# One head at a time: the maxima and exponentials of an attention stage interleaved with the copies of turned probabilities, on one core

## The chip, the cores and the metric

The kernel runs on one core of one Trainium2 chip. The metric is the device time of one execution in microseconds (us). Before the change it is 9375.8 us, the median of three runs (9374.69 to 9380.69).

## The reference

A batch of 16 sequences of 512 tokens with 1024 features passes through one block of two parts, all in float32:

```python
x = x + xattn(layernorm(x), ctx, ctx, Wc, bc)   # ctx: (16, 512, 256)
x = x + ffn(layernorm(x), gate_kernel, gate_proj, up_proj, down_proj)
...
# xattn: 16 query heads of 64 in 4 groups; a group of 4 heads shares its keys and its values
scores = einsum('bghsd,bgtd->bghst', qh, kh) * scale
out = einsum('bghsd...', softmax(scores) @ vh) @ Wc.T + bc
# ffn: 32 experts, the best 8 per token
w, chosen = top_k(softmax(x2d @ gate_kernel), 8); w = w / sum(w)
expert_out = (silu(rows @ gate_proj[e]) * (rows @ up_proj[e])) @ down_proj[e]
output = sum over the 8 of w * expert_out
```

## The kernel before

The kernel has four stages: a setup, the attention stage, a small stage that makes a schedule of expert tiles, and the expert stage. The change is in the attention stage alone.

The attention stage goes over 64 tiles of 128 tokens, four to a sequence. The position of a tile in its sequence is called s (0 to 3). The tiles of the first and of the last sequence are written out; those of the 14 sequences between them are one hardware loop, whose body holds four tiles (`all_tiles`, with `Fori`, L250). Each engine has an instruction stream of its own and its own copy of that loop, so it branches back 13 times.

A tile has 16 steps, one for each head h. The order on each engine is written by hand, and engines meet through semaphores alone; an instruction that waits holds up everything behind it on its engine. Per head:

- TensorE multiplies queries and keys (`scores`, L794) for two heads at once, an even and an odd one, into two banks of PSUM. This happens in each odd step h, for the heads h+3 and h+4 (`AHEAD` is 3; 16 to 19 are the heads 0 to 3 of the next tile). `scores` first waits until the exponentials of all earlier heads are done (`exp_ready`), since they still read these two banks. So in step 3 the scores of heads 6 and 7 wait for the exponential of head 5.
- VectorE takes the negated row maximum (`maximum`, L586), ScalarE the exponential with its row sum (`exponent`, L473).
- TensorE turns the probabilities of head h (`transpose_probs`, L810). The result is copied out of PSUM (`copy_probs`), for three heads of four by ScalarE (L481) and for the second of each group by VectorE (L601).
- TensorE multiplies them with the values (`values`, L833), a group of four heads at a time, and, in even steps, does a piece of six matmuls of the output projection of the tile before (`project`, L852).

Beside this run, at steps set by a table of numbers:

- the output of a group is scaled by VectorE (`normalise_out`, L610), split into a high part by ScalarE (`split_out_hi`, L490) and a low part by VectorE (`split_out_lo`, L615; it waits for the high part);
- the next tile's rows are brought to mean 0 and variance 1 (statistics on VectorE L566 in steps 1 and 2, `normalise1` L444 on ScalarE), split (`queries_hi` L451 on ScalarE) and turned on TensorE (L769);
- the tile two back is normalised for the router (`normalise2`, L496, on ScalarE), its rows are turned on TensorE in steps 4 and 5 (`transpose_xn2`, L868, which waits for `normalise2`) and multiplied in step 6 (`router`, L874);
- the residual sum and its statistics for the tile before are on VectorE (`residual` L626, `statistics2`), the choice of experts for the tile two back too (`choose`, `mark`, `choice` L659), and the table entries for the tile three back (`take_ranks`, `place`, `enter`);
- at s = 0 and s = 3 the keys are turned on TensorE (L778), split by ScalarE (`keys_hi`, L466) and VectorE (`keys_lo`, L581).

The order inside a step is that of the statements in each engine's `tile(t)`.

Of the kernel before, what the change touches and what calls it, by code (L numbers as in the profile page):

```python
# [56 lines left out]
def moe_block(nc, x, ctx_in, Wc, bc, gate_w, gate_proj, up_proj, down_proj, out):  # L57
# [36 lines left out]
    with top:  # L94
# [13 lines left out]
        with attention_mem:  # L108
# [106 lines left out]
            INVERT = {4 * g + 2: g for g in range(G)}  # L215
            OUT_NORM = {0: (1, 2), 4: (1, 3), 8: (0, 0), 12: (0, 1)}
            DVE_HEAD = 1
            VALUE_CHUNKS = {1: (0, 1), 3: (2, 3)}

            PROJECT = {h: (1, h // GROUP_HEADS // 2, h % 8, h % 8 + 2) for h in range(0, H, 2)}  # L220
            NEXT_STATS, NEXT_FACTORS, NEXT_NORM, NEXT_SPLIT, NEXT_QUERIES, NEXT_BIAS = (1, 2), 2, 6, 8, (10, 11, 12, 13), 8
            RESIDUAL, STATS2 = (8, 15), (11, 15)
            FACTORS2, NORM2, TRANSPOSE2, ROUTER, CHOOSE, MARK, TOP_EXP = 0, 2, (4, 5), 6, 7, (11, 13), 8
            RANKS, TAKE_RANKS, PLACE, ENTER = 1, 2, 3, 5
# [215 lines left out]
            def _(act):  # L440
# [27 lines left out]
                def exponent(i, h):  # L468
                    act.wait_ge(max_ready, H * i + h + 1)
                    wait(act, pt_done, H * i + h - 3)  # L470
                    if h % GROUP_HEADS == 0:
                        wait(act, inverse_ready, G * (i - 1) + h // GROUP_HEADS + 1)
                    act.activation(probs[h % 4][:, :], S_BANK[h % 2][:, :], ACT.Exp, bias=neg_max[:, h:h + 1],  # L473
                                   accum_out=row_sum[:, h:h + 1]).then_inc(exp_ready, 1)
# [37 lines left out]
                def tile(t):  # L512
                    i = t.i
                    for h in range(H):
                        if h % GROUP_HEADS != DVE_HEAD:
                            copy_probs(i, h)
                        if h % 2:
                            for ahead in (h + AHEAD, h + AHEAD + 1):
                                if ahead < H:
                                    exponent(i, ahead)  # L520
                                elif t.next:
                                    exponent(i + 1, ahead - H)
                        if h in OUT_NORM and (t.back1 or not OUT_NORM[h][0]):
                            split_out_hi(i - OUT_NORM[h][0], OUT_NORM[h][1])
                        for b, g in groups_at(t, h, VALUES):
# [22 lines left out]
                for n in range(4):  # L548
                    copy_queries(0, 0, n)
                for h in range(AHEAD + 1):  # L550
                    exponent(0, h)
# [11 lines left out]
            def _(dve):  # L563
# [128 lines left out]
                def tile(t):  # L692
                    i = t.i
                    for h in range(H):
                        if h % 2:
                            for ahead in (h + AHEAD, h + AHEAD + 1):
                                if ahead < H:
                                    maximum(i, ahead)
                                elif t.next:
                                    maximum(i + 1, ahead - H)  # L700
                        if h in OUT_NORM and (t.back1 or not OUT_NORM[h][0]):
                            normalise_out(i - OUT_NORM[h][0], OUT_NORM[h][1])
                        if t.back1 and h == RESIDUAL[0]:
# [3 lines left out]
                        if h % GROUP_HEADS == DVE_HEAD:  # L707
                            copy_probs(i, h)
                        if h - 1 in OUT_NORM and (t.back1 or not OUT_NORM[h - 1][0]):
                            split_out_lo(i - OUT_NORM[h - 1][0], OUT_NORM[h - 1][1])  # L710
                        for b, g in groups_at(t, h - 1, KEYS):
                            keys_lo(b, g)
# [25 lines left out]
                for g in range(2):  # L738
                    keys_lo(0, g)
                for h in range(AHEAD + 1):  # L740
                    maximum(0, h)
# [942 lines left out]
```

## Time and profile before

| What | Value |
| --- | --- |
| median of three runs | 9375.8 us |
| the profiled execution's own time | 9380.69 us |
| its span, first to last instruction | 9378.8 us |
| TensorE busy over the span | 9127.3 us (97%) |
| VectorE busy | 6316.0 us (67%) |
| ScalarE busy | 4154.0 us (44%) |
| GpSimd busy | 5272.6 us (56%) |
| mean granted TensorE clock | 0.991 |

A row of the timeline gives the start of an instruction in us from the start of the span, its duration, engine, line of the kernel, operation and tiles; in brackets stands how long the engine was idle ahead of it and what ended that. Rows of the same kind that follow each other are merged (x2). Busy times of TensorE are those of overlapping matmuls, so its busy share says little of how tightly they follow each other; the distances between starts say more. A row of windows gives the stretch, its length, the busy time and number of instructions of PE (TensorE's matmuls), PEld (its weight loads), DVE (VectorE), ACT (ScalarE) and POOL (GpSimd), then TensorE's granted clock as a share, the share of the DMA engines and GB/s. On ScalarE and VectorE an instruction's start may lie a tenth of a microsecond ahead of the end of the one before it.

### The profile page before, as it was taken

How to read it: one execution, taken by the hardware profiler on the slowest of the kernel's cores; microseconds unless marked ns; L12 is line 12 of the kernel's file. 1: busy time of each engine (PE TensorE's matmuls, PEld its weight loads, DVE VectorE, ACT ScalarE, POOL GpSimd, SP SyncE). 2: the span in 40 equal slices, each digit the busy share in tenths (PEclk: the TensorE clock that was granted, in tenths of full speed). 3: DMA queues.
4: the chain of work that ended last, by engine and by line, in shares of the span. 5: the costliest groups of instructions: out<-in, count | busy, mean ns of one | idle time of the engine just before them, and what ended most of it. 6: DMA issues, size and time to landing. Idle time of an engine off the chain costs nothing.

```text
span 9378.8 us, 175738 instructions
## 1 busy us (share of the span) xinstructions
PE 9127.3 (97%) x47664; PEld 7348.5 (78%) x47665; DVE 6316.0 (67%) x9152; ACT 4154.0 (44%) x6947; POOL 5272.6 (56%) x4825
## 2 busy tenths in 40 slices
PE   8999999999959999999999999999999999999999
PEld 5666666666647888888888888888888888888888
DVE  5666666666646767777666677677777677766676
ACT  5666666666633333343333333333333333333333
POOL 2444444444446656666555666566666556656564
PEclk9999999999979999999999999999999999999999
DMA  2121212112124545555444455455555455544554
GB/s 96 57 60 59 62 55 63 54 58 64 52 63 107 118 107 118 116 131 127 109 108 110 111 132 116 107 114 114 117 116 128 104 125 113 116 107 111 127 114 82
DMA packets 787086, 926.19 MB, mean 99 GB/s; under 512 B 403473, under 2 KB 600081, under 8 KB 786578
## 3 DMA queue, kind: packets, MB, share of 16 engines
q0 software_dynamic: 209920, 604.72, 29.5%
q1 hardware_dynamic: 430866, 165.82, 7.2%
q10 hardware_dynamic: 145920, 151.01, 5.0%
q8 instruction: 186, 3.05, 0.1%
q14 instruction: 194, 1.59, 0.1%
HBM read 1076.32 MB, written 376.45 MB: 155 GB/s over the span
## 4 chain that ended last, share of the span: by engine, by line
PE 67%; issue 1%; DVE 1%; ACTq 1%; ACT 0%; POOL 0%; DMA 0%; DVEq 0%; SPq 0%; POOLq 0%
PE bank L1593 44%; PE bank L1616 23%; DVE xT_lo L1501 0%; ACTq L1395 0%; ACTq L1387 0%; ACT xT_hi L1408 0%; POOL xg L1341 0%; DVE rows_out L1531 0%; ACTq L1385 0%; DMA entry_in<-slot_table 0%; DVE xT L1496 0%; DMA xg<-xn_rows,gather_row 0%; DVE h_lo L1524 0%; DVE h L1519 0%; DVE gu_lo L1507 0%
## 5 line engine op out<-in xcount | busy, mean ns | idle before, releaser
L1341 POOL DMA_INDIRECT xg<-xn_rows,gather_row x2304 | 2961.7, 1285 | 1823.0 <-PE bank L1593 1338.9
L1593 PE MATMUL bank<-xT_hi,gu_hi 128*128 128x512 f32 (+2 forms) x6912 | 2556.6, 370 | 118.5 <-DVE xT_lo L1501 113.1
L1593 PE MATMUL bank<-xT_lo,gu_hi 128*128 128x512 f32 (+2 forms) x6912 | 2543.1, 368 | 0.0
L1593 PE MATMUL bank<-xT_hi,gu_lo 128*128 128x512 f32 (+2 forms) x6912 | 2542.9, 368 | 0.0
L1426 ACT ACTIVATE gated<-bank 128x512 f32<-128x512 f32 x432 | 258.6, 599 | 3021.4 <-PE bank L1593 3003.5
L1593 PEld LDWEIGHTS bank<-xT_hi,gu_hi 128*128 128x128 f32 x6912 | 1299.1, 188 | 305.0 <-issue 89.8
L1353 POOL DMA_INDIRECT out_rows<-rows_out,entry_now x576 | 1109.7, 1927 | 700.8 <-DVE rows_out L1531 411.0
L1593 PEld LDWEIGHTS bank<-xT_lo,gu_hi 128*128 128x128 f32 x6912 | 1299.7, 188 | 158.0
L1593 PEld LDWEIGHTS bank<-xT_hi,gu_lo 128*128 128x128 f32 x6912 | 1299.0, 188 | 158.4
L1496 DVE STREAM_TRANSPOSE xT<-xg 128x512 f32<-128x512 f32 x1152 | 1283.9, 1156 | 12.2 <-DMA xg<-xn_rows,gather_row 12.2
L1616 PE MATMUL bank<-d_hi,h_hi 128*128 128x512 f32 x3162 | 1244.8, 394 | 18.9 <-DVE h_lo L1524 8.8
L1616 PE MATMUL bank<-d_hi,h_lo 128*128 128x512 f32 x3162 | 1234.1, 390 | 0.0
L1616 PE MATMUL bank<-d_lo,h_hi 128*128 128x512 f32 x3162 | 1233.2, 390 | 0.0
L586 DVE TENSOR_REDUCE neg_max<-bank 128x1 f32<-128x512 f32 x1024 | 657.8, 684 | 782.4 <-PE bank L794 782.4
L1507 DVE TENSOR_TENSOR gu_lo<-gu_raw,gu_hi 128x2048 fp32r<-128x2048 f32 x432 | 973.8, 2285 | 153.6 <-ACT gu_hi L1415 153.6
L1519 DVE TENSOR_TENSOR h<-bank,gated 128x512 f32<-128x512 f32 x432 | 297.3, 688 | 1071.1 <-ACT gated L1426 1064.1
L407 POOL DMA_INDIRECT slot_table<-entry,slot_i x512 | 506.4, 989 | 724.3 <-ACT pT L481 577.9
L1415 ACT ACTIVATE gu_hi<-gu_raw 128x2048 fp32r<-128x2048 f32 x432 | 809.4, 1909 | 59.7 <-DMA gu_raw<-in_L_ffn_up_proj 59.7
L1531 DVE TENSOR_SCALAR rows_out<-bank,entry_now 128x512 f32<-128x512 f32 x576 | 430.8, 748 | 575.6 <-PE bank L1616 575.6
L1408 ACT ACTIVATE xT_hi<-xT 128x512 fp32r<-128x512 f32 x1152 | 673.6, 623 | 310.9 <-issue 287.7
L1501 DVE TENSOR_TENSOR xT_lo<-xT,xT_hi 128x512 fp32r<-128x512 f32 x1152 | 751.2, 684 | 84.1 <-ACT xT_hi L1408 84.1
L473 ACT ACTIVATE probs<-bank,neg_max 128x512 f32<-128x512 f32 x1024 | 692.3, 683 | 238.2 <-DVE neg_max L586 238.1
(158 smaller groups left out, 12330.6 us busy)
## 6 DMA issues: line engine op xcount, KB each, us to landing
d_raw<-in_L_ffn_down_proj ACTq DMA_DIRECT2D x144, 1536.0 KB
gu_raw<-in_L_ffn_gate_proj ACTq DMA_DIRECT2D x145, 1024.0 KB
gu_raw<-in_L_ffn_up_proj ACTq DMA_DIRECT2D x145, 1024.0 KB
gu_raw<-in_L_ffn_gate_proj ACTq DMA_DIRECT2D x145, 512.0 KB
gu_raw<-in_L_ffn_up_proj ACTq DMA_DIRECT2D x145, 512.0 KB
xg<-xn_rows,gather_row POOLq DMA_INDIRECT x2304
x_t<-in_x SPq DMA_DIRECT2D x64, 512.0 KB, 4.7
inv_wide<-inverse_sums SPq DMA_DIRECT2D x512, 64.0 KB
```

The costliest lines, as they stand in the source:

```text
L407: pool.indirect_dma_start(out=table, out_offset=bass.IndirectOffsetOnAxis(ap=slot_i[:, k:k + 1], axis=0), in_=entry[:, k, :], in_offset=No ...
L473: act.activation(probs[h % 4][:, :], S_BANK[h % 2][:, :], ACT.Exp, bias=neg_max[:, h:h + 1], accum_out=row_sum[:, h:h + 1]).then_inc(exp_r ...
L586: dve.tensor_reduce(neg_max[:, h:h + 1], S_BANK[h % 2][:, :], AX.X, ALU.max, negate=True).then_inc(max_ready, 1)
L1341: pool.indirect_dma_start(out=xg[:, m, :], out_offset=None, in_=quarter_rows, in_offset=bass.IndirectOffsetOnAxis(ap=gather_row[:, m:m + 1 ...
L1353: pool.indirect_dma_start(out=out, out_offset=bass.IndirectOffsetOnAxis(ap=entry_now[:, q, 0:1], axis=0), in_=rows_out[:, q, :], in_offset ...
L1408: act.activation(xT_hi[:, c, :], xT[:, c, :], ACT.Copy).then_inc(xt_hi, 1)
L1415: act.activation(gu_hi[:, :, :, cols], gu_raw[:, :, :, cols].rearrange("p n c m -> p c n m"), ACT.Copy).then_inc(guhi_ready, 1)
L1496: dve.transpose(xT[:, :, 2 * pair * QUAD:2 * (pair + 1) * QUAD].rearrange("p c (m r) -> p m c r", r=QUAD), xg[:, 2 * pair:2 * pair + 2, :] ...
L1501: dve.tensor_tensor(xT_lo[:, c, :], xT[:, c, :], xT_hi[:, c, :].bitcast(F32), ALU.subtract).then_inc(xt_lo, 1)
L1507: dve.tensor_tensor(gu_lo[:, :, :, cols], gu_raw[:, :, :, cols].rearrange("p n c m -> p c n m"), gu_hi[:, :, :, cols].bitcast(F32), ALU.su ...
L1593: last = nc.tensor.matmul(bank[:, 0:cols], w[:, c, n, j * P:(j + 1) * P], v[:, c, 0:cols], start=(c == 0 and w is gu_hi and v is xT_hi), s ...
L1616: last = nc.tensor.matmul(D_BANK[q][n][:, 0:cols], v[:, k, q * P:(q + 1) * P], w[:, k, n * 512:n * 512 + cols], start=(k == ks[0] == 0 and ...
```

## The change

In every step, VectorE and ScalarE now handle exactly one head: step h does the maximum and the exponential of head h+3. Before, each odd step did those of heads h+3 and h+4 back to back, and even steps none. TensorE's order is the same in both kernels, two heads of scores per odd step.

`normalise_out` moves behind `copy_probs` in its step, `split_out_hi` moves from the step of `normalise_out` to the step after it, `keys_lo` moves from the step after the turned keys to the same step, `normalise2` from step 2 to step 3, and the split of the next queries (`queries_hi` on ScalarE, `queries_lo` on GpSimd) from step 8 to step 7.

```diff
+            OUT_SPLIT = {h + 1: back_group for h, back_group in OUT_NORM.items()}
...
-            NEXT_STATS, NEXT_FACTORS, NEXT_NORM, NEXT_SPLIT, NEXT_QUERIES, NEXT_BIAS = (1, 2), 2, 6, 8, (10, 11, 12, 13), 8
+            NEXT_STATS, NEXT_FACTORS, NEXT_NORM, NEXT_SPLIT, NEXT_QUERIES, NEXT_BIAS = (1, 2), 2, 6, 7, (10, 11, 12, 13), 8
...
-            FACTORS2, NORM2, TRANSPOSE2, ROUTER, CHOOSE, MARK, TOP_EXP = 0, 2, (4, 5), 6, 7, (11, 13), 8
+            FACTORS2, NORM2, TRANSPOSE2, ROUTER, CHOOSE, MARK, TOP_EXP = 0, 3, (4, 5), 6, 7, (11, 13), 8
...
@@ ScalarE, tile(t)
                         if h % GROUP_HEADS != DVE_HEAD:
                             copy_probs(i, h)
-                        if h % 2:
-                            for ahead in (h + AHEAD, h + AHEAD + 1):
-                                if ahead < H:
-                                    exponent(i, ahead)
-                                elif t.next:
-                                    exponent(i + 1, ahead - H)
-                        if h in OUT_NORM and (t.back1 or not OUT_NORM[h][0]):
-                            split_out_hi(i - OUT_NORM[h][0], OUT_NORM[h][1])
+                        if h + AHEAD < H:
+                            exponent(i, h + AHEAD)
+                        elif t.next:
+                            exponent(i + 1, h + AHEAD - H)
+                        if h in OUT_SPLIT and (t.back1 or not OUT_SPLIT[h][0]):
+                            split_out_hi(i - OUT_SPLIT[h][0], OUT_SPLIT[h][1])
...
@@ VectorE, tile(t)
-                        if h % 2:
-                            for ahead in (h + AHEAD, h + AHEAD + 1):
-                                if ahead < H:
-                                    maximum(i, ahead)
-                                elif t.next:
-                                    maximum(i + 1, ahead - H)
-                        if h in OUT_NORM and (t.back1 or not OUT_NORM[h][0]):
-                            normalise_out(i - OUT_NORM[h][0], OUT_NORM[h][1])
+                        if h + AHEAD < H:
+                            maximum(i, h + AHEAD)
+                        elif t.next:
+                            maximum(i + 1, h + AHEAD - H)
...
-                        if h - 1 in OUT_NORM and (t.back1 or not OUT_NORM[h - 1][0]):
-                            split_out_lo(i - OUT_NORM[h - 1][0], OUT_NORM[h - 1][1])
-                        for b, g in groups_at(t, h - 1, KEYS):
+                        if h in OUT_NORM and (t.back1 or not OUT_NORM[h][0]):
+                            normalise_out(i - OUT_NORM[h][0], OUT_NORM[h][1])
+                        if h in OUT_SPLIT and (t.back1 or not OUT_SPLIT[h][0]):
+                            split_out_lo(i - OUT_SPLIT[h][0], OUT_SPLIT[h][1])
+                        for b, g in groups_at(t, h, KEYS):
                             keys_lo(b, g)
```

Ahead of the first tile, both engines now prepare heads 0 to 2 instead of 0 to 3.

VectorE in the first steps of a tile (here the last tile of the first sequence), before. `neg_max<-bank0` is the maximum of an even head, `<-bank1` of an odd one, `pT` the copy of turned probabilities, `oT_lo` the low split, `bn1` the statistics of the next tile's rows, `row_inv` and `inv_turned` the inverse row sums:

```order
L586 TENSOR_REDUCE neg_max<-bank0 128x1
L586 TENSOR_REDUCE neg_max<-bank1 128x1
L601 COPY pT0<-bank3 128x4x128
L615 TENSOR_TENSOR oT_lo<-o_norm,oT_hi 128x256
L566 BN_STATS bn1<-x_t3 128x6
L592 RECIPROCAL row_inv<-row_sum 128x4
L595 STREAM_TRANSPOSE inv_turned0<-row_inv 128x32
L566 BN_STATS bn1<-x_t3 128x6
L570 BN_AGGR mv1<-bn1 128x2
```

The same place of VectorE after the change:

```order
L585 TENSOR_REDUCE neg_max<-bank0 128x1
L600 COPY pT0<-bank3 128x4x128
L614 TENSOR_TENSOR oT_lo<-o_norm,oT_hi 128x256
L565 BN_STATS bn1<-x_t3 128x6
L585 TENSOR_REDUCE neg_max<-bank1 128x1
L591 RECIPROCAL row_inv<-row_sum 128x4
L594 STREAM_TRANSPOSE inv_turned0<-row_inv 128x32
L565 BN_STATS bn1<-x_t3 128x6
L569 BN_AGGR mv1<-bn1 128x2
```

The maximum of the odd head (head 5) stands behind a copy, the low split and a piece of statistics, where it stood right behind that of head 4.

ScalarE from the exponential of head 5 (`probs1`) to the first copy for the router (`xn2T`), before:

```order
L473 ACTIVATE probs1,row_sum<-bank1,neg_max 128x512
L481 ACTIVATE pT0<-bank2 128x4x128
L496 ACTIVATE xn2<-x2,ln2 128x1024
L481 ACTIVATE pT0<-bank3 128x4x128
L473 ACTIVATE probs2,row_sum<-bank0,neg_max 128x512
L473 ACTIVATE probs3,row_sum<-bank1,neg_max 128x512
L481 ACTIVATE pT1<-bank2 128x4x128
L490 ACTIVATE oT_hi<-o_norm 128x256
L503 ACTIVATE xn2T<-bank7 128x512
```

The same place of ScalarE after the change:

```order
L482 ACTIVATE pT0<-bank2 128x4x128
L474 ACTIVATE probs1,row_sum<-bank1,neg_max 128x512
L482 ACTIVATE pT0<-bank3 128x4x128
L474 ACTIVATE probs2,row_sum<-bank0,neg_max 128x512
L497 ACTIVATE xn2<-x2,ln2 128x1024
L482 ACTIVATE pT1<-bank2 128x4x128
L474 ACTIVATE probs3,row_sum<-bank1,neg_max 128x512
L504 ACTIVATE xn2T<-bank7 128x512
```

The exponential of head 5 stands behind the copy of head 2, and `xn2` (`normalise2`) behind the copy of head 3 and the exponential of head 6.

VectorE at the end of the loop body and past its branch, before. The two rows behind the branch are those of the last sequence; the loop body begins with the same instructions:

```order
L586 TENSOR_REDUCE neg_max<-bank0 128x1
L586 TENSOR_REDUCE neg_max<-bank1 128x1
L580 REGISTER_ALU
L581 TENSOR_TENSOR kT_lo<-bank5,kT_hi 128x512
L626 TENSOR_TENSOR x2<-bank7,x_t2 128x512
L566 BN_STATS bn2<-x2 128x6
L570 BN_AGGR mv2<-bn2 128x2
L250 REGISTER_ALU
L250 COMPARE_AND_BRANCH
L610 TENSOR_TENSOR o_norm<-bank4,inv_wide0 128x256
L586 TENSOR_REDUCE neg_max<-bank0 128x1
```

The same place of VectorE after the change:

```order
L580 TENSOR_TENSOR kT_lo<-bank5,kT_hi 128x512
L584 REGISTER_ALU
L585 TENSOR_REDUCE neg_max<-bank0 128x1
L625 TENSOR_TENSOR x2<-bank7,x_t2 128x512
L565 BN_STATS bn2<-x2 128x6
L569 BN_AGGR mv2<-bn2 128x2
L251 REGISTER_ALU
L251 COMPARE_AND_BRANCH
L585 TENSOR_REDUCE neg_max<-bank1 128x1
L609 TENSOR_TENSOR o_norm<-bank4,inv_wide0 128x256
```

The maximum of head 3 of the next tile now stands behind the branch, where it stood ahead of it.

## Rows read from the trace of the kernel before

**Rows 1.** Windows: the attention stage (columns explained under the table above).

```profile
100.00:2700.00 2600.00, 2552.40 (x16929) 1720.26 (x16928) 1635.60 (x3803) 1663.87 (x3812) 1150.40 (x1857) 1.00 0.20 58
```

**Rows 2.** Timeline of TensorE, one tile (s = 3), from its step 1.

```profile
1499.19 0.49 PE L794 MATMUL bank<-kT_hi,qT 64*128 64x512 f32 x2
...
1503.72 0.50 PE L794 MATMUL bank<-kT_hi,qT 64*128 64x512 f32 x2
...
1506.71 0.60 PE L868 MATMUL bank<-ident,xn 128*128 128x128 f32 x4
...
1515.86 0.50 PE L794 MATMUL bank<-kT_hi,qT 64*128 64x512 f32 x2
...
1516.77 0.65 PE L810 MATMUL bank<-ident,probs 128*128 128x128 f32 x4
...
1520.36 0.50 PE L794 MATMUL bank<-kT_hi,qT 64*128 64x512 f32 x2
...
1530.70 0.50 PE L794 MATMUL bank<-kT_hi,qT 64*128 64x512 f32 x2
```

**Rows 3.** Timeline of VectorE, the same tile, steps 1 and 13.

```profile
1500.19 1.29 DVE L586 TENSOR_REDUCE neg_max<-bank 128x1 f32<-128x512 f32 x2 [1.09 <-PE bank L794]
...
1501.99 0.42 DVE L615 TENSOR_TENSOR oT_lo<-o_norm,oT_hi 128x256 fp32r<-128x256 f32 x1
1502.32 0.69 DVE L566 BATCH_NORM_STATS2 bn<-x_t 128x6 f32<-128x512 f32 x1
...
1533.84 0.61 DVE L659 TENSOR_REDUCE chosen<-hot 128x32 bf16<-128x256 f32 x1
```

**Rows 4.** Timeline of ScalarE, the same tile.

```profile
1500.91 0.69 ACT L473 ACTIVATE probs<-bank,neg_max 128x512 f32<-128x512 f32 x1 [1.29 <-DVE neg_max L586]
...
1501.59 0.68 ACT L473 ACTIVATE probs<-bank,neg_max 128x512 f32<-128x512 f32 x1
...
1503.73 1.24 ACT L496 ACTIVATE xn<-x,ln 128x1024 f32<-128x1024 f32 x1 [0.70 <-POOL ln L380]
...
1517.46 0.60 ACT L481 ACTIVATE pT<-bank 128x512 f32<-128x512 f32 x1 [3.42 <-PE bank L810]
1517.95 0.68 ACT L473 ACTIVATE probs<-bank,neg_max 128x512 f32<-128x512 f32 x1
...
1521.10 1.04 ACT L451 ACTIVATE xq<-xn 128x1024 fp32r<-128x1024 f32 x1
```

**Rows 5.** Timeline of the first tile, where scores wait for an exponential.

```profile
77.33 0.70 ACT L473 ACTIVATE probs<-bank,neg_max 128x512 f32<-128x512 f32 x1
...
78.27 0.50 PE L794 MATMUL bank<-kT_hi,qT 64*128 64x512 f32 x2 [0.69 <-ACT probs L473]
```

**Rows 6.** Timeline at a branch back: VectorE, then TensorE.

```profile
1536.96 1.29 DVE L586 TENSOR_REDUCE neg_max<-bank 128x1 f32<-128x512 f32 x2 [2.09 <-PE bank L794]
...
1540.32 0.21 DVE L570 BATCH_NORM_AGGREGATE mv<-bn 128x2 f32<-128x12 f32 x1 [0.15 <-DVE bn L566]
1546.07 0.42 DVE L610 TENSOR_TENSOR o_norm<-bank,inv_wide 128x256 f32<-128x256 f32 x1 [5.54 <-issue]
...
1535.96 0.50 PE L794 MATMUL bank<-kT_hi,qT 64*128 64x512 f32 x2
...
1541.89 0.49 PE L794 MATMUL bank<-kT_hi,qT 64*128 64x512 f32 x2
```

**Rows 7.** Waits of VectorE and TensorE, 100 to 2700 us (total, times, longest).

```profile
DVE o_norm L610 <- issue: 64.6, 14, 6.1
...
PE bank L874 <- ACT xn2T L503: 15.3, 59, 0.3
PE bank L778 <- DVE o_norm L610: 11.6, 9, 2.1
```

**Rows 8.** Windows behind two branches back: TensorE's clock low, and not.

```profile
384.40:387.85 3.45, 3.33 (x10) 2.57 (x10) 3.02 (x8) 3.35 (x9) 0.00 (x0) 0.51 0.01 2
1546.60:1550.05 3.45, 3.34 (x20) 2.35 (x20) 3.05 (x8) 3.42 (x9) 0.00 (x0) 1.00 0.00 0
```

More of the change, by code:

```diff
@@ L549, in _ @@
                     copy_queries(0, 0, n)
-                for h in range(AHEAD + 1):
+                for h in range(AHEAD):
                     exponent(0, h)
@@ L739, in _ @@
                     keys_lo(0, g)
-                for h in range(AHEAD + 1):
+                for h in range(AHEAD):
                     maximum(0, h)
```

## The prediction, made before the changed kernel had run

> **What bounds the kernel now.** First the stage: only attention is touched. The windows show it from 100 to 2700 us with TensorE busy 2552.4 of 2600 us at full clock, VectorE 63% and ScalarE 64% [rows 1]. Overlapping matmuls can hide short stalls in such a share, so next I read TensorE's timeline for distances between starts. From one pair of scores to the next it takes 4.53 us (steps 1 to 3), 4.50 us (7 to 9) and, with the turning of keys at s = 3, 5.26 us (13 to 15) [rows 2, 6], with no wait named in between. Then the waits, for what could be won: TensorE waits 15.3 us for the copy ahead of the router and 11.6 us for `normalise_out` ahead of the turned keys, and once per branch back of its own [rows 7, 6]: 5.93 us from scores to scores where 4.5 is usual. So TensorE is the bound, almost without holes, and the change doesn't touch its order. It can win little; it can lose in every tile wherever an exponential, a maximum or `normalise2` comes later than TensorE's fixed order needs it.
>
> **Distances for the sum.** A maximum starts 1.00 us after its scores (1499.19 to 1500.19) [rows 2, 3]. The exponential starts 0.72 after the maximum (1500.19 to 1500.91), ScalarE's next instruction 0.68 after that [rows 3, 4]. The next scores start 0.94 after the exponential that they wait for [rows 5]: the only place where the trace shows them waiting is the first tile. Turned probabilities start 0.91 after scores, their copy on ScalarE 0.69 later (1516.77 to 1517.46), an exponential behind the copy 0.49 later [rows 2, 4]. All below is counted from the start of the pair of scores just before.
>
> **Step 3, the scores of heads 6 and 7 (wait for the exponential of head 5).** Now VectorE does maxima 4 and 5 together, so the exponential of 5 starts at 1501.59, 2.13 us ahead of those scores; 0.94 is needed [rows 2, 4]. Changed, maximum 5 stands behind copy, low split and statistics. The high split now comes after exponential 4 on ScalarE (1.72 + 0.68 = 2.40, done at about 2.82 as it is 0.42 long like the low one), the low split on VectorE follows at 2.86, statistics 0.33 later at 3.19 (the distance of 1501.99 to 1502.32), maximum 5 about 0.60 later at 3.79, exponential 4.51, scores 5.45. Against 4.53 that is 0.92 late.
>
> **Step 4, the turned rows of the router's input.** They start 2.99 after the scores of step 3 (1503.72 to 1506.71) and need `normalise2`, which now runs from 1503.73 to 1504.97, 1.7 us early [rows 2, 4]. Changed, it stands behind copy 3 (0.91 + 0.69 = 1.60) and exponential 6 (2.09): it starts at 2.77, ends at 4.01, the matmuls follow at 4.06. That is 1.07 late. The wait covers what copy 4 and exponential 7 would cost behind it, so step 5 costs nothing more.
>
> **Step 9, the scores of heads 12 and 13 (wait for exponential 11).** Copy 7 at 1.60, exponential 10 at 2.09, then `queries_hi`, moved here, at 2.77. It takes 1.04, of which the next may overlap 0.11 [rows 4]: copy 8 at 3.70, exponential 11 at 4.19, scores 5.13. Against 4.50: 0.63. GpSimd's half, moved too, only delays scatters behind it, which nobody in this stage waits for soon.
>
> **Step 15, heads 18 and 19.** High split at 2.40, low split 2.86, `choice` 3.19 and 0.61 long [rows 3], maximum 17 about 3.70, exponential 4.42, scores 5.36. At s = 3 these come at 5.26 already [rows 2, 6]: 0.10. Elsewhere, without the turned keys of about 0.36, at 4.90: 0.46.
>
> **From tile to tile.** Maximum 3 of the next tile moves behind residual and statistics. The last of these, the aggregate, now starts at 4.36 (1535.96 to 1540.32) behind two maxima and the low keys [rows 6]; with one maximum and no low keys, some 0.6 us each, at 3.16. Maximum 3 starts at 3.31, exponential 4.03, scores 4.97 against 4.5: 0.47.
>
> **At s = 0** step 3 has 0.36 more cover (0.56 left), but the low keys now wait on VectorE inside step 2 for the high keys behind exponential 5 (5.19 to 5.80). Behind them stand the ranks and the second statistics, about 1.5 us. Maximum 6 starts at 7.95, 2.50 after its scores; exponential 3.22, `normalise2` 3.90 to 5.14, turned rows 5.19: 2.20 late.
>
> **The branch back.** VectorE stands still after its branch: 5.54 us in the row, and 64.6 us over the stage for 13 branches, 4.97 each [rows 6, 7]. Now the first instruction behind it is `normalise_out`, wanted two steps later, and costs TensorE only the 11.6 us. Changed, it is maximum 3, on which the scores of step 1 hang: 3.16 + 0.21 + 4.97 = 8.34, exponential 9.06, scores 10.0. Against 5.93: 4.07 late, 53 us for 13. The 11.6 us go. The Trainium skill, "Runtime: NRT & Kernel Launch", section "Instruction fetch mechanics", says that a taken branch out of the fetched window forces a fetch before execution goes on; by that rule the stall stays whatever stands ahead of the branch, and nothing in the sum changes.
>
> **The clock.** In front of these scores TensorE idles over 5 us. Behind one idle of about 2 us at a branch back, the clock was granted at 0.51 (1.2 GHz) for 3.45 us, and 10 matmuls started where 20 do in the same stretch behind another [rows 8]. That costs between 0 (no drop) and half of 3.45, 1.7 us; I take 1.0, 13 us in all.
>
> **The sum.** A sequence: s = 0: 0.56 + 2.20 + 0.63 + 0.46 = 3.85. s = 1 and 2: 0.92 + 1.07 + 0.63 + 0.46 = 3.08 each. s = 3: 0.92 + 1.07 + 0.63 + 0.10 = 2.72. Three joints between its tiles, 1.41. Together 14.1 us; 16 sequences, of which the first lacks its back half and the last its front, count as 15.5: 219 us. With 53 at the branches, 1 for the two plain joints of sequences, 13 for the clock, less 12: 274 us. The profiled execution took 9380.7 us, so 9655 us; the median of the runs is 5 us below it, so 9650 us. Gains: for the edits that only bring a copy or a split nearer I count nothing, as TensorE doesn't wait for these.
>
> Both ends: the latency of 0.94 and the guessed 1.5 and 0.6 us may each be off by 0.2 where they enter. Four places a tile at 0.2 are 0.8 us, 50 us over the stage, and the clock adds 13 down or 9 up: 9580 to 9720 for this case alone.
>
> **Rivals.**
> - *Only the branch costs.* If ScalarE's and VectorE's slack absorbs the steps (they are idle over a third of the time [rows 1]), what is left is 53 + 13 - 12 = 54 us: 9430 us. Against it: a wait in order is not absorbed by idle time that lies elsewhere. 6 in 100.
> - *The clock falls in every sequence or tile.* The wait of 2.20 at s = 0 is as long as the one that dropped the clock; the four others of a tile are shorter but close together. If the clock fell once a tile, 64 times 1.0 to 1.7 us come on top, 64 to 109 us: 9710 to 9760 us. Against it: other waits before the turned keys, up to 2.1 us, nearly all left the stage at full clock [rows 1, 7]. 14 in 100. The Trainium skill, "TensorE: Matmul & The Clock Gate", section "A second HAM failure mode: psum-queue depth-cycling", says that frequent short idles between groups of matmuls can make the clock swing; by that rule this rival would be the likeliest case.
> - *Faster: the copies come sooner.* In even steps ScalarE now copies turned probabilities ahead of the odd exponential, 0.68 us earlier. If TensorE's gaps of some 0.3 us between kinds of matmul were waits for such a copy, it would win up to that in 8 steps a tile; at a tenth of a microsecond each, 51 us over 64 tiles, with 27 us of the two named waits: 9300 us. It decides only if the exponentials aren't late, that is if the scores need less than 0.3 us after an exponential rather than 0.94. Against it: the gaps are alike where the copy is long done. 4 in 100.
> - *Nothing:* the slack is larger than read and the branch's stall is hidden: 9376 us. 4 in 100.
>
> My case has 72 in 100. A measurement of this kernel can tell about 0.2% from no change: faster 0.04, same 0.04, slower 0.92. The range reaches from a half-absorbed sum, 9540, to the lower end of the clock's rival, 9730.
>
> **What would show it.** In the profile after: waits of the scores (L791) for exponentials and of the turned router rows (L865) for `xn2`, of which before has next to none; a tile at s = 1 or 2 longer by 3 to 3.6 us; the last instruction before VectorE's stall an aggregate, the first after it a maximum, and TensorE idle over 5 us there, 13 times, with the clock at 0.5 behind it; the expert stage unchanged. I'm wrong if the tiles at s = 1 and 2 keep their length, or if the waits lie at other steps than 3, 4, 9, 15 and the joint.

## The result, and the profile after

| | before | after |
|---|---|---|
| median of the runs (4 each, same chip) | 9378.24 us | 9766.96 us |
| lowest to highest | 9374.69 to 9385.11 | 9765.42 to 9777.83 |
| ratio, 95% interval | | 1.0416 (1.0398 to 1.0434) |
| profiled execution, span | 9380.7, 9378.8 us | 9771.55, 9769.4 us |

The change makes the kernel 4.2% slower, 389 us. The forecast was 9650 us with a range up to 9730: the direction and most of the waits were right, but 117 us are missing from it, and the time lies outside the range.

The windows of the kernel after, for the stretch that [rows 1] shows of before (start and end, length, then busy time with the count of PE, PEld, VectorE, ScalarE and GpSimd, granted clock, DMA share, GB/s). Behind it stand two short windows: the same place of two neighbouring tiles.

```profile
100.00:2700.00 2600.00, 2298.58 (x14748) 1524.41 (x14750) 1497.60 (x3316) 1482.05 (x3333) 978.36 (x1620) 0.98 0.18 51
1078.50:1081.90 3.40, 3.39 (x27) 2.29 (x28) 2.36 (x5) 1.91 (x5) 0.70 (x1) 1.00 0.02 1
1125.10:1128.51 3.41, 3.41 (x19) 1.94 (x17) 2.31 (x4) 1.75 (x4) 0.36 (x1) 0.50 0.10 28
```

TensorE is busy 2298.58 of 2600 us where it was 2552.4. The clock is no longer at 1.00: in the second short window it was granted at 0.50 (1.2 GHz), and 19 matmul records started where the tile before has 27.

The waits of the kernel after, all of attention from 100 to 3080 us (who waited, for whom, then us in all, times, longest):

```profile
PE bank L791 <- ACT probs L474: 233.9, 288, 2.1
PE bank L865 <- ACT xn L497: 70.3, 62, 2.1
PE bank L871 <- ACT xn2T L504: 11.7, 47, 0.3
DVE neg_max L585 <- issue: 42.8, 13, 3.4
```

The scores (L791) now wait 288 times for an exponential, the router's turned rows (L865) once a tile for `normalise2` (the view names its output `xn`). Before had neither to speak of [rows 7]. The wait of the turned keys for `normalise_out`, 11.6 us in [rows 7], is gone. VectorE's stall behind the branch has become 3.3 us on average (42.8 by 13), from 4.97 [rows 7].

To see where those waits lie I measured the distance from one start of TensorE to the next, step by step, in 60 tiles (15 sequences), in both traces. The forecast of each place is multiplied out for the same 60 tiles:

| place | forecast per tile | measured per tile | forecast, 60 tiles | measured, 60 tiles |
|---|---|---|---|---|
| step 3, scores 6 and 7 | 0.92 (s = 0: 0.56) | 0.79 (0.14) | 50 us | 37.6 us |
| step 4, router's turned rows | 1.07 (s = 0: 2.20) | 1.05 (2.09) | 81 | 78.4 |
| step 9, scores 12 and 13 | 0.63 | 0.53 | 38 | 31.8 |
| **step 11, scores 14 and 15** | **not in the sum** | **1.91 (s = 3: 1.45)** | **0** | **107.5** |
| step 15, scores 18 and 19 | 0.46 (s = 3: 0.10) | 0.63 (0.18) | 22 | 31.3 |
| joints and branches, scores 4 and 5 | 0.47 (branch 4.07) | 0.32 (branch about 2.0) | 75 | 40.6 |
| turned keys, router's copy | gain | gain | -12 | -19.0 |
| clock | 13 drops of 1.0 | 38 drops of about 1.5 | 13 | 59 |

The row of joints and branches counts only the time just ahead of the scores, outside stretches at low clock. From scores to scores, as the forecast counted a branch, the 13 branches took 6.01 us on average before and take 8.29 us now, 2.28 us more each.

The measured column adds to 367 us. Another 16.5 us are lost ahead of it, in the first tiles, and some 5 us lie outside both, which makes 389. One row of the table stands out: step 11.

**What happens there.** TensorE's starts of scores in a tile at s = 2 of the kernel after, steps 9 and 11 (start, us, engine, line, operation, in brackets the idle time before it and its releaser):

```profile
1071.82 0.50 PE L791 MATMUL bank<-kT_hi,qT 64*128 64x512 f32 x2 [0.45 <-ACT probs L474]
...
1078.51 0.50 PE L791 MATMUL bank<-kT_hi,qT 64*128 64x512 f32 x2 [1.84 <-ACT probs L474]
```

6.69 us from scores to scores, and 1.84 us of idle TensorE ahead of the second. It waits for the exponential of head 13, and that for its maximum. VectorE, ScalarE and GpSimd between the two:

```profile
1072.82 0.69 DVE L585 TENSOR_REDUCE neg_max<-bank 128x1 f32<-128x512 f32 x1 [1.66 <-PE bank L791]
1073.42 0.68 DVE L600 COPY pT<-bank 128x512 f32<-128x512 f32 x1
1074.65 2.39 DVE L614 TENSOR_TENSOR oT_lo<-o_norm,oT_hi 128x256 fp32r<-128x256 f32 x1 [0.55 <-ACT oT_hi L491]
1076.97 0.68 DVE L585 TENSOR_REDUCE neg_max<-bank 128x1 f32<-128x512 f32 x1
...
1074.22 0.41 ACT L491 ACTIVATE oT_hi<-o_norm 128x256 fp32r<-128x256 f32 x1
1077.68 0.69 ACT L474 ACTIVATE probs<-bank,neg_max 128x512 f32<-128x512 f32 x1 [2.07 <-DVE neg_max L585]
...
1074.35 2.40 POOL L396 TENSOR_TENSOR x_t<-x_t,bias_row 128x1024 f32<-128x1024 f32 x1
```

The low split (`oT_lo`) starts 2.83 us after the scores, where the forecast's way of counting has it at 2.86. But it lasts 2.39 us, not 0.42. GpSimd had begun to add the bias row (`x_t<-x_t,bias_row`) 0.30 us earlier, and the low split ends 0.29 us after GpSimd does. Maximum 13, which the change put behind this split, comes 2 us late, and exponential 13 and scores 14 after it.

This collision was there before, and could have been read. The low split's durations over the whole of attention (ns, shortest, median, longest), before and after:

```profile
L615 DVE TENSOR_TENSOR oT_lo<-o_norm,oT_hi x256: 411/415/1897, 81.0 to 2701.2; 128x256 fp32r<-128x256 f32 x128
```

```profile
L614 DVE TENSOR_TENSOR oT_lo<-o_norm,oT_hi x256: 412/426/2393, 87.5 to 3087.1; 128x256 fp32r<-128x256 f32 x128
```

The medians agree, and hide it. In each trace 63 of the 256 are longer than 0.6 us, one a tile. The place in the tile of [rows 2 to 4], before:

```profile
1521.35 1.29 DVE L586 TENSOR_REDUCE neg_max<-bank 128x1 f32<-128x512 f32 x2 [0.98 <-PE bank L794]
1522.56 0.68 DVE L601 COPY pT<-bank 128x512 f32<-128x512 f32 x1
1523.16 1.83 DVE L615 TENSOR_TENSOR oT_lo<-o_norm,oT_hi 128x256 fp32r<-128x256 f32 x1
...
1522.32 2.38 POOL L390 TENSOR_TENSOR xq<-xn,xq 128x1024 fp32r<-128x1024 f32 x1 [2.40 <-ACT xq L451]
```

Here too the split ends 0.29 us after GpSimd's instruction. But maxima 12 and 13 (the `x2`) both stood ahead of it, and nobody waited. The Trainium skill, "SBUF — State Buffer", section "🔬 SBUF: two separate sides", says that a VectorE instruction with two operands in SBUF and a GpSimd instruction that reads SBUF shut each other out, and that the second to issue waits until the first is done. The trace agrees: `o_norm` and `oT_hi` both lie in SBUF, and each of the 63 long splits of after ends 0.28 to 0.29 us behind GpSimd's addition. Not all are 2.39 us long: they start 0.30 to 1.60 us into the addition, and the later the start, the shorter the split (1.05 us at the shortest).

### The profile page after: what moved, and what is told of

Read it like the earlier page. It is cut to its first block, busy times and chain, and to the rows that moved or that the text cites. A ratio compares the mean times of both kernels' runs of the same rounds, so it can differ in the third digit from the quotient of the medians.

```text
span 9769.4 us, 175724 instructions
## 1 busy us (share of the span) xinstructions
PE 9218.2 (94%) x47664; PEld 7383.6 (76%) x47665; DVE 6401.2 (66%) x9152; ACT 4185.8 (43%) x6947; POOL 5238.8 (54%) x4825
## 4 chain that ended last, share of the span: by engine, by line
PE 63%; DVE 1%; issue 1%; ACTq 1%; ACT 0%; POOL 0%; DMA 0%; DVEq 0%; SPq 0%; POOLq 0%
PE bank L1590 42%; PE bank L1613 21%; DVE xT_lo L1498 0%; ACTq L1392 0%; ACTq L1384 0%; ACT xT_hi L1405 0%; POOL xg L1338 0%; DVE rows_out L1528 0%; DVE gu_lo L1504 0%; ACTq L1382 0%; DVE xT L1493 0%; DVE h L1516 0%; DVE h_lo L1521 0%; DVE h_hi L1519 0%; DMA entry_in<-slot_table 0%
## 5 line engine op out<-in xcount | busy, mean ns | idle before, releaser
L585 DVE TENSOR_REDUCE neg_max<-bank 128x1 f32<-128x512 f32 x1024 | 699.0, 683 | 961.6 <-PE bank L791 905.2
```

The lines of the kernel that those rows point to most:

```text
L585: dve.tensor_reduce(neg_max[:, h:h + 1], S_BANK[h % 2][:, :], AX.X, ALU.max, negate=True).then_inc(max_ready, 1)
```

## The experiments

My theory after the trace: the steps of the forecast hold, and the rest is maximum 13 behind a low split that GpSimd's addition stretches, with the clock drops that such idle time brings. The rival: the waits are one tangle on three engines, so that taking one away lets another appear. Times are medians; each ratio is against runs of the kernel before on the same chip.

### Step 11: take the collision away, or the maximum out from behind it

The bias addition four steps later, all else as after:

```diff
-            ... NEXT_QUERIES, NEXT_BIAS = (1, 2), 2, 6, 7, (10, 11, 12, 13), 8
+            ... NEXT_QUERIES, NEXT_BIAS = (1, 2), 2, 6, 7, (10, 11, 12, 13), 12
```

> The changed kernel with one number changed: GpSimd adds the bias (`add_bias`, 2.4 us) in step 12 instead of step 8. Theory (GpSimd blocks VectorE's low split): in the changed kernel the low split of step 9 takes 2.39 us instead of 0.42 because it starts 0.3 us after `add_bias`, and the maximum of head 13 stands behind it. With the bias moved, the low split takes 0.42 us again, the waits of TensorE in step 11 (107.5 us over 60 tiles) go, and with them most of the drops of the clock: 9767 - 108 - about 45 = about 9615 us. Rival (handshake): the low split is late because it waits for ScalarE's high split; then nothing changes, 9767 us.

Measured: 9607.58 us, 1.0241 (1.0224 to 1.0258). Step 11 costs 0.0 us, and the clock drops 12 times instead of 38. The same split of the same tile, and the scores of steps 9 and 11, now:

```profile
1070.88 0.43 DVE L614 TENSOR_TENSOR oT_lo<-o_norm,oT_hi 128x256 fp32r<-128x256 f32 x1 [0.55 <-ACT oT_hi L491]
1071.23 0.68 DVE L585 TENSOR_REDUCE neg_max<-bank 128x1 f32<-128x512 f32 x1
...
1068.05 0.50 PE L791 MATMUL bank<-kT_hi,qT 64*128 64x512 f32 x2 [0.45 <-ACT probs L474]
...
1072.82 0.49 PE L791 MATMUL bank<-kT_hi,qT 64*128 64x512 f32 x2
```

4.77 us instead of 6.69. One number that sets when GpSimd works is worth 160 us: 9607.58 against 9766.96.

The other way round, the collision stays and the maximum goes ahead of it:

```diff
-                        if h + AHEAD < H:
+                        if h == 9:
+                            maximum(i, h + AHEAD)
+                            maximum(i, h + AHEAD + 1)
+                        elif h == 10:
+                            pass
+                        elif h + AHEAD < H:
```

> The changed kernel, but VectorE does the maximum of head 13 in step 9, right behind that of head 12, instead of in step 10 behind copy and low split. GpSimd is as in the changed kernel, so the low split is still held up. Theory (what costs is the maximum queued behind a low split that GpSimd holds up): low splits of about 2.4 us stay in the trace, the waits of step 11 go, 9767 - 108 - about 45 for the clock = about 9615 us, as with the bias moved. Rival (any VectorE work that GpSimd stretches delays TensorE, by whatever path): 9700 us or more.

Measured: 9613.58 us, 1.0241 (1.0225 to 1.0257). Its VectorE and TensorE at that place:

```profile
1068.46 1.29 DVE L585 TENSOR_REDUCE neg_max<-bank 128x1 f32<-128x512 f32 x2 [1.65 <-PE bank L796]
1070.30 2.40 DVE L614 TENSOR_TENSOR oT_lo<-o_norm,oT_hi 128x256 fp32r<-128x256 f32 x1
...
1067.47 0.50 PE L796 MATMUL bank<-kT_hi,qT 64*128 64x512 f32 x2 [0.46 <-ACT probs L474]
...
1072.24 0.49 PE L796 MATMUL bank<-kT_hi,qT 64*128 64x512 f32 x2
```

The split is as long as in after, 2.40 us, and the scores are 4.77 us apart all the same. So the long split costs nothing by itself: it needs a maximum queued behind it. The two kernels together show the cause, and neither alone would. 14 clock drops. In both, every drop lies behind a branch back, at s = 0; in after 29 of the 38 lie right behind the late scores of step 11.

### The terms of the forecast, one at a time

`normalise2` back in step 2:

```diff
-            FACTORS2, NORM2, ... = 0, 3, ...
+            FACTORS2, NORM2, ... = 0, 2, ...
```

> The changed kernel with `normalise2` back in step 2. Theory: it then stands ahead of copy 3 and exponential 6 and ends well ahead of the turned router rows: their waits (78 us over 60 tiles) go, and about 12 us come back at s = 0 in step 5, where the maximum of head 7 is late: 9767 - 66 - a few drops of the clock = about 9695 us. Rival (TensorE then waits at the next scores instead, as exponential 7 is what ends last): 9767 us or little less.

Measured: 9665.21 us, 1.0305 (1.0288 to 1.0322). The 78.4 us of step 4 are gone, 6.4 us of them return in step 5, the other places stay as they were; 30 clock drops. The profiled executions differ by 109 us, of which 91 lie in attention; the other 18 lie outside it, where the edit changes nothing, and were not followed.

The same number in the kernel before, the other way:

```diff
-            FACTORS2, NORM2, ... = 0, 2, ...
+            FACTORS2, NORM2, ... = 0, 3, ...
```

> The kernel before with one number changed: `normalise2` in step 3 instead of step 2. There it stands behind copy 3 and both exponentials 6 and 7, ends about 4.7 us after the scores of step 3, and the turned router rows, due at 3.0, wait 1.7 us: 62 tiles, 107 us, and some drops of the clock: 9490 to 9520 us. Rival (ScalarE's slack takes it): 9380 us.

Measured: 9520.65 us, 1.0142 (1.0127 to 1.0158), at the upper end of what was expected. The wait of the router's rows in it, all of attention:

```profile
PE bank L868 <- ACT xn L496: 112.8, 63, 2.9
```

It costs more here than in after, 119.0 us by the distances and some 15 for the clock against 78.4: with exponentials in pairs, two stand ahead of `normalise2` in step 3.

The split of the queries back in step 8:

```diff
-            ... NEXT_SPLIT, ... = ..., 7, ...
+            ... NEXT_SPLIT, ... = ..., 8, ...
```

> The changed kernel with the split of the next queries back in step 8, on ScalarE and GpSimd. Theory: step 9 loses its 0.53 us (32 us), since nothing long stands ahead of exponential 11 any more. GpSimd's `queries_lo` then runs from about 1.1 to 3.5 us after the scores of step 9, the low split asks at 2.9 and waits for its end only, so step 11 is 0.2 to 0.6 us late instead of 1.9: 9767 - 32 - 84 - 40 for the clock = about 9610 us. Rival (the collision has nothing to do with where the queries are split): 9735 us.

Measured: 9609.39 us, 1.0236 (1.022 to 1.0252). Step 9 falls from 31.8 to 3.0 us and step 11 from 107.5 to 22.7. This edit moves GpSimd's half of the split as well, so that the addition behind it comes later and mostly misses the low split.

The opposite edit in the kernel before:

```diff
-            ... NEXT_SPLIT, ... = ..., 8, ...
+            ... NEXT_SPLIT, ... = ..., 7, ...
```

> The kernel before with the split of the next queries in step 7 instead of 8, on ScalarE and GpSimd. Theory: with both exponentials ahead of it nothing waits for it, and with both maxima ahead of the low split nothing is behind a held-up low split either: no change, 9380 to 9390 us. Rival (the move itself costs, as in the changed kernel): 32 us or more, 9415 us.

Measured: 9387.06 us, 1.000 (0.999 to 1.001). There exponential 11 was long done when its scores came, and both maxima stood ahead of the low split.

Maximum 3 of the next tile at the end of step 15, ahead of the statistics and the branch:

```diff
-                        if h + AHEAD < H:
+                        if h == 0:
+                            pass
+                        elif h + AHEAD < H:
...
+                            if h == H - 1:
+                                maximum(i + 1, AHEAD)
```

> The changed kernel, but VectorE does the maximum of head 3 of the next tile at the end of step 15 instead of in step 0, which at the end of a loop body is ahead of the branch back. Theory (that maximum makes the lateness of the joint, 0.3 us a tile and 1.8 at a branch): 40.6 us go, up to 8 us of the turned keys' wait come back: 9767 - 33 = about 9734 us, and TensorE's idle at the branch is that of its own branch alone. Rival (ScalarE's order makes the joint late, exponential 3 behind copy 0): 9767 us.

Measured: 9740.27 us, 1.0377 (1.0359 to 1.0394). Joints and branches fall from 40.6 to 6.9 us (again outside stretches at low clock); step 3 takes 6.4 of it back, and the clock drops 42 times. VectorE's stall stays at 3.3 us. So the maximum behind the branch is the cause of that term, and its whole worth is some 34 us, not 75.

### Which engine's order costs

VectorE's order as before, ScalarE's as after (`normalise2` and the split of queries too), shown against before, at ScalarE's place:

```diff
-                        if h % 2:
-                            for ahead in (h + AHEAD, h + AHEAD + 1):
...
+                        if h + AHEAD < H:
+                            exponent(i, h + AHEAD)
...
+                        if h in OUT_SPLIT and (t.back1 or not OUT_SPLIT[h][0]):
+                            split_out_hi(i - OUT_SPLIT[h][0], OUT_SPLIT[h][1])
```

> VectorE's order is that of the kernel before (two maxima in each odd step), all else is the changed kernel. Theory (the odd maximum behind other work on VectorE makes most of the loss): the waits of steps 3, 11, 15 and of the joint go down to what ScalarE's order alone costs (0.15 us each); the turned router rows stay 1.05 us late and step 9 0.53 us late: 9378 + 63 + 32 + 25 = about 9500 us, with few drops of the clock. Rival (ScalarE's interleaved order makes the loss): at least 9650 us.

Measured: 9494.32 us, 1.0119 (1.0103 to 1.0136). Steps 3, 11 and 15 are gone, and the plain joints but for 0.1 us each; left are 65.2 us at step 4 and 29.7 at step 9, the two terms that hang on ScalarE. The branches are not gone: from scores to scores they take 8.07 us on average where before takes 6.01, some 27 us for 13, although VectorE's order there is that of before. All 10 clock drops of this run lie in them; how much of the 27 us is the clock was not taken apart. Against before this kernel loses 113 us where after loses 389, so VectorE's new order makes 276 of them.

The reverse, ScalarE's exponentials and high splits in the old order, VectorE's as after:

```diff
-                        if h + AHEAD < H:
-                            exponent(i, h + AHEAD)
...
+                        if h % 2:
+                            for ahead in (h + AHEAD, h + AHEAD + 1):
```

> ScalarE's exponentials and high splits stand as in the kernel before (two exponentials in each odd step), VectorE is that of the changed kernel, `normalise2` stays in step 3 and the split of the queries in step 7. Theory: step 3 stays 0.8 us late (VectorE's order), step 9 loses its 0.53, the router rows come about 2.3 us late instead of 1.05, since exponential 7 and the maximum behind `place` now stand ahead of `normalise2`; the high split comes early, so the low split of step 9 starts ahead of `add_bias`, is 0.42 us long, and step 11 loses its 1.9 us: 9767 + 75 - 32 - 108 - 40 = about 9660 us. Rival (ScalarE's order makes the loss): near 9450 us.

Measured: 9973.05 us, 1.0633 (1.0615 to 1.0651), a miss by over 300 us. Its waits in attention:

```profile
PE bank L867 <- ACT xn L497: 145.6, 58, 4.2
PE bank L873 <- ACT xn2T L504: 106.4, 58, 2.0
PE bank L793 <- ACT probs L474: 77.4, 116, 5.2
```

Steps 9 and 11 went, as expected, and step 4 came to the 2.3 to 2.5 us a tile that were expected (161.7 us). Three things were not: the router's copy (L873) now waits, 1.6 us a tile by the distances, as it stands behind exponential 9, whose maximum in VectorE's new order comes behind `enter`; each branch costs 4.4 us just ahead of the scores; and the clock drops 123 times, some 215 us at 1.75 each. Here my theory's list of places was too short and the rival was right: half of the change on one engine makes pairs that wait for each other at new places.

Only the maxima and exponentials one per step on both engines, everything else as before (shown against before, VectorE; ScalarE alike with `exponent`):

```diff
-                        if h % 2:
-                            for ahead in (h + AHEAD, h + AHEAD + 1):
-                                if ahead < H:
-                                    maximum(i, ahead)
-                                elif t.next:
-                                    maximum(i + 1, ahead - H)
+                        if h + AHEAD < H:
+                            maximum(i, h + AHEAD)
+                        elif t.next:
+                            maximum(i + 1, h + AHEAD - H)
```

> The kernel before with maxima and exponentials one per step as in the change, but nothing else moved (`normalise2` in step 2, queries split in step 8, output splits and low keys where they stood). Theory, from the same distances: step 3 0.25 us late, step 15 0.15, the joint 0.3 (each less than in the change, as the high split is early), step 11 1.1 to 1.4 late, as the low split now meets GpSimd's `queries_lo` with maximum 13 behind it, the branches 1.7 us each, less the 13 us of the turned keys, some 20 us for the clock: 15 + 7 + 15 + 75 + 22 - 13 + 20 = 141, about 9525 us. Rival (the interleaving itself is free, the moved steps cost): 9385 us.

Measured: 9552.47 us, 1.0175 (1.0158 to 1.0192). Per tile: step 3 0.23 us, step 11 0.98, step 15 0.18, joints 0.31. The steps came in as expected; the branch did not, at 4.4 us just ahead of the scores instead of 1.7. So the interleaving alone makes 166 us, under half of the 389, and the small moves that came with it add the rest. The terms do not simply add: the split in step 7 costs nothing in the kernel before, `normalise2` in step 3 costs more there than in after, and a branch costs 4.4 us here and 2.0 in after.

### A version that beats both

The kernel before with two moves: the router's product behind `project` in even steps of TensorE, so that its copy has time, and VectorE's `normalise_out` of the last group at the end of step 15, ahead of the branch:

```diff
-                        if h in OUT_NORM and (t.back1 or not OUT_NORM[h][0]):
+                        if h and h in OUT_NORM and (t.back1 or not OUT_NORM[h][0]):
...
+                        if h == H - 1 and t.next:
+                            normalise_out(i, 2)
...
+                        if h % 2 == 0:
+                            project_at(t, h)
```

> The kernel before with two moves. TensorE does the router's matmuls of step 6 behind the piece of projection instead of ahead of it, which covers the 0.41 us that they wait for their copy (25 us over 62 tiles). VectorE scales the output of group 2 at the end of step 15, ahead of the branch back, instead of in step 0 behind it, so that the turned keys don't wait for it (14 us). If both are what they look like: 9380 - 39 = about 9341 us. If TensorE is limited elsewhere in these steps, no change.

Measured: 9351.96 us (9348.11 to 9354.86), 0.996 (0.9947 to 0.9974) of before. Two of TensorE's waits in it, 100 to 2700 us:

```profile
PE bank L796 <- ACT probs L473: 15.9, 11, 1.8
...
PE bank L876 <- ACT xn2T L503: 1.4, 2, 0.7
```

In [rows 7] the copy's wait is 15.3 us; the 11.6 us for `o_norm` there have no row any more. But the starts of TensorE show that only one of the two moves paid. From the scores of step 5 to those of step 7 it now takes 6.63 us instead of 7.22, in nearly every tile, which makes 35 of the 36 us. The other move gained nothing: over steps 1 and 3 behind the 13 branches, scores to scores, the kernel takes 162.3 us where before takes 159.8. VectorE's stall is still there. Now the first maximum stands right behind it, and in its place the scores wait for an exponential, 11 times (L796). A wait that goes from the list is not yet time won.

## Why the prediction was wrong, point by point

- *What bounds the kernel.* Right: TensorE without holes and its order fixed, so little to win and much to lose.
- *Step 3:* 0.92 forecast, 0.79 measured; at s = 0, 0.56 and 0.14. Right in kind, and at s = 1 to 3 nearly in every distance: in a tile of after, maximum 5 starts 3.78 us after the scores where 3.79 were counted. Too long was the 0.94 us from an exponential to the scores, read from the one wait in the first tile [rows 5]; in after it is 0.83. Why so little is lost at s = 0 was not followed.
- *Step 4:* 1.07 and 1.05, at s = 0 2.20 and 2.09. Right, and with `normalise2` back in step 2 the term goes.
- *Step 9:* 0.63 and 0.53. Right, and the 0.1 us between them is again 0.94 instead of 0.83; split back in step 8, the term goes.
- *Step 11: the step that failed.* The prediction has no paragraph on it. It walked the steps in which something visibly stood ahead of an odd maximum and took the low split as 0.42 us long from one row [rows 3]. With 0.42 the step does cost nothing, as the kernel with the bias addition moved shows; with the 2.39 us that the split of step 9 mostly lasts it costs 1.91. 107.5 us, plus most of the clock drops. This is the whole of the difference between 9650 and 9767 by size, as the other misses nearly cancel. Without this one collision the kernel takes 9607.58 us, which lies inside the range. The prediction had named the sign itself, a wait at another step than 3, 4, 9, 15 and the joint. The tiles at s = 1 and 2 show it too: without a clock drop they are 5.3 us longer than before, where 3 to 3.6 us were forecast.
- *Step 15:* 0.46 and 0.63, at s = 3 0.10 and 0.18. Right in kind, a third too small.
- *From tile to tile:* 0.47 and 0.32. Right in kind; 0.11 of the difference is the same latency.
- *The branch:* mis-sized. 4.07 forecast, 2.28 measured from scores to scores. The chain was as forecast, an aggregate ahead of the stall and a maximum behind it:

```profile
1186.77 0.21 DVE L569 BATCH_NORM_AGGREGATE mv<-bn 128x2 f32<-128x12 f32 x1 [0.15 <-DVE bn L565]
1190.23 0.69 DVE L585 TENSOR_REDUCE neg_max<-bank 128x1 f32<-128x512 f32 x1 [3.25 <-issue]
...
1183.54 0.51 PE L791 MATMUL bank<-kT_hi,qT 64*128 64x512 f32 x2
1188.09 0.65 PE L807 MATMUL bank<-ident,probs 128*128 128x128 f32 x4 [1.98 <-issue]
1191.78 0.50 PE L791 MATMUL bank<-kT_hi,qT 64*128 64x512 f32 x2 [1.64 <-ACT probs L474]
```

  The scores are 8.24 us apart where 10.0 was forecast. The stall is 3.25 us, not the 4.97 taken from [rows 7]. That it "stays whatever stands ahead" holds only for its being there. TensorE idles 1.98 and 1.64 us there, not over 5. In the interleaving alone, where the stall is 5.1 us (65.7 by 13), the scores are 10.58 us apart, 4.57 more than before and near the forecast.
- *The clock:* mis-sized. 13 drops at 1.0 us were forecast, 38 came at about 1.5: tiles at s = 1 and 2 that have a drop take 47.15 us, those without 45.65, and before 40.37. By count that is midway between the 13 of the forecast and the 64 of the rival that had them in every tile; by time the rival's 9710 to 9760 us came nearer, but by luck. It had the drops come from the waits on the list. Most hang on the wait of step 11, which it did not know either: without it 12 to 14 are left, all behind branches, and the other steps' waits drop the clock in no tile at s = 1 to 3. The Trainium skill, "TensorE: Matmul & The Clock Gate", section "A second HAM failure mode: psum-queue depth-cycling", has the clock swing with frequent short idles. The trace agrees in part: it drops in 35 of 60 tiles (three have two drops), not in all.
- *The gains:* the turned keys gave 13.5 us where 12 were forecast, the router's copy another 5.5.
- *The range.* It allowed 0.2 us at four places a tile. It held no room for a place that was not on the list.

**What stays open.** Why VectorE's stall behind the branch is about 3.3 us in some of these kernels and 5 in others was not tested; the instructions ahead of it do not settle it, since it stays at 3.3 us with maximum 3 moved ahead of the branch. VectorE's own order does not settle it at all: with the order of before and ScalarE's of after it is 4.1 us (53.0 by 13), and with the order of after and ScalarE's of before it is 3.3 us at two branches and 4.8 to 5.7 at the others. Why an idle time of the same length drops the clock in some tiles and not in others is open too. So is the time outside attention, which differs by up to 25 us between these profiles although no edit touches it. The 16.5 us of the first tiles were not followed up.

## What to carry to other kernels

Before an instruction is queued behind another, look at that one's longest duration at that very place, not at its median: a second operand in SBUF and a GpSimd instruction at the same time can make 0.42 us into 2.4. Write down every step of a loop body with what now stands ahead of each awaited instruction, also those in which nothing seems to change; here the entries of the list were nearly right, and one place was missing from it. On a bound engine with a fixed order, free time of the others is worth something only ahead of what is waited for: here two maxima back to back, in time, beat an even spread.

## What the runs showed of the hardware

- A VectorE low split of 128x256 with both inputs in SBUF: 0.43 us alone, 2.39 us when it started 0.30 us into a GpSimd addition of 2.40 us. It ended 0.28 to 0.29 us after the addition, in 63 of 63 cases. A VectorE copy out of PSUM was not held up: in before, 60 of them overlapped such a GpSimd instruction and lasted 0.68 us, as the others did.
- One clock drop of after lasted 3.41 us at 0.50 and cost about 1.5 us of a TensorE-bound tile; with the interleaving alone, 12 of 13 lasted 6.83 us. In after a drop followed the wait of step 11 (1.84 us of idle TensorE in the tile shown, which had no drop) in 23 of 30 tiles at s = 1 and 2, and in 1 of 15 at s = 3, where that step loses 1.45 us instead of 1.91.
- The same branch of the same loop stalled VectorE 3.3 us on average in some builds, 4.1 in one and 5.0 to 5.2 in others. Within one run it is not always alike: 3.2 to 3.4 us in after, 3.8 to 6.1 in before.
- From the start of an exponential on ScalarE to the start of the scores that wait for it: 0.83 us in after.
